# Layer 1 of a two-layer mixture network: rows scattered by token into expert regions, tiles loaded by plain DMA

## The edit

After the change each token of layer 1 is scattered to a place of its own, by 32 indirect DMAs on GpSimd of 128 rows each, into `sorted_rows`: eight regions in DRAM, one per expert, each with space for all tokens. Choices, ranks and places are worked out in four units of eight tiles (`choose_unit`, `rank`, `place_unit`, `weigh_unit`), in between the convolution blocks. A row holds the normalised token, its weight, its number and its residual (258 floats). Rows past the last token of an expert are filled with a row that scatters to nowhere. In the loop a tile is a contiguous block of a region, loaded by SyncE with a plain DMA at an address from `row_tab`; the result is made from `xg` itself, and `kept`, the gather, `src_tab` and `ret_tab` are gone from layer 1. Layer 0's results are fetched to `fetched` (in the space of `xd`) instead of to `ws`. The copies of the first expert weights are on ScalarE in both versions.

```diff
-        rows = [nc.dram_tensor(f"rows{l}", [TOK, ROWS[l]], F32).ap() for l in range(2)]
+        rows = nc.dram_tensor("rows", [TOK, ROW], F32).ap()
+        sorted_rows = nc.dram_tensor("sorted_rows", [E * CAP + P, WIDE], F32).ap()
...
+            def load_rows():
+
+                def step(part, t):
+                    t.wait(sp, ym_ready, UNROLL)
+                    sp.reg_load(at_row[t.u], row_tab[0:1, bass.ds(t.j, 1)])
+                    at = sp.snap(at_row[t.u], min_val=0, max_val=E * CAP)
+                    sp.dma_start(xg[t.u][:, :], sorted_rows[bass.ds(at, P), :]).then_inc(row_loaded[t.u], 16)
+
+                sp.wait_ge(exp_tab_ready, 2)
+                sp.wait_ge(void_filled, 16 * (E + 1))
+                sp.wait_ge(row_scattered, 16 * ALL)
+                schedule(sp, 1, {"load": 0}, step)
...
+            def scatter_rows(k):
+
+                s = k // 2
+                pool.wait_ge(place_ready, k + 1)
+                pool.wait_ge(weight_ready, k + 1)
+                wait_emptied(pool, "CO", s, 2 * (k % 2) + 1)
+                for t in range(UNIT * k, UNIT * k + UNIT):
+                    if t % 4 == 0:
+                        pool.wait_ge(row_normal, t // 4 + 1)
+                    pool.indirect_dma_start(
+                        out=sorted_rows, out_offset=bass.IndirectOffsetOnAxis(ap=place[:, t:t + 1], axis=0),
+                        in_=wide[:, t, :], in_offset=None,
+                        bounds_check=E * CAP - 1, oob_is_err=False).then_inc(row_scattered, 16)
...
-                pool.wait_ge(rows_stored, 16 * HALVES * (1, 3)[l])
-                schedule(pool, l, {"gather": GATHERED, "scatter": 0} if l else {"gather": GATHERED}, step)
+                if l == 0:
+                    pool.wait_ge(rows_stored, 16 * HALVES)
+                schedule(pool, l, {"scatter": 0} if l else {"gather": GATHERED}, step)
...
-                        t.wait_round(pe, xg_loaded)
+                        t.wait_loaded(pe)
...
             convolve(1, 1)
+            rank(1)
             turn_half("CT", 1, "conv", 3)
             turn_back(1, 0)
-            logits(1, 0, 2)
-            logits(1, 0, 3)
+            turn_back(1, 1)
+            for g in (0, 1):
+                turn_tokens(1, 1, g)
+            for g in (0, 1):
+                logits(1, 1, g)
             convolve(1, 2)
-            turn_tokens(1, 1, 0)
-            turn_back(1, 1)
+            rank(2)
+            turn_back(1, 2)
             convolve(1, 3)
-            logits(1, 1, 0)
-            turn_tokens(1, 1, 1)
-            turn_back(1, 2)
-            logits(1, 1, 1)
-            turn_back(1, 3)
             turn_tokens(1, 1, 2)
             logits(1, 1, 2)
+            turn_back(1, 3)
             turn_tokens(1, 1, 3)
             logits(1, 1, 3)
-            invert(1)
+            rank(3)
             mixture(1)
...
-                            ins = v.scalar_tensor_tensor(y[t.u][:, :], p_y[t.r][:, 0:P], wt[t.u][:, 0:1], kept[t.u][:, :], ALU.mult, ALU.add)
+                            ins = v.scalar_tensor_tensor(y[t.u][:, :], p_y[t.r][:, 0:P], xg[t.u][:, P:P + 1], xg[t.u][:, ROW:], ALU.mult, ALU.add)
...
-                        if l:
-                            v.tensor_copy(kept[t.u][:, :], xg[t.u][:, ROW:])
```

More of the change, by code:

```diff
@@ L53 @@
 ROW = P + 2
-ROWS = (ROW, ROW + P)
+WIDE = ROW + P
+CAP = TOK + P
+UNIT = NT // 2
+UNITS = ALL // UNIT
 NOWHERE = 1 << 20
@@ L64 @@
     + [("RT0", 0, 1, "D")] + [("RT0", 0, g, "A") for g in (2, 3)] + [("RT0", 1, g, "A") for g in range(4)]
-    + [("CT", 0, g, "D") for g in range(4)] + [("CO", 0, 0, "D"), ("CO", 0, 1, "D")]
[4 rows of a table removed]
+    + [("CT", 0, g, "D") for g in range(4)] + [("CO", 0, 0, "D"), ("CO", 0, 1, "D"), ("CT", 1, 0, "D")]
[3 rows of a table added]
 )
@@ L150, in program @@
         tab = sb("tab", [P, 5, MOST])
+        region = sb("region", [P, UNITS + 1, E])
+        place = sb("place", [P, ALL], I32)
+        fill_at = sb("fill_at", [P, E], I32)
+        row_tab = sb("row_tab", [P, MOST], I32)
+        void = sb("void", [P, WIDE])
         def pairs_of(xpad, at, n):
@@ L171, in program @@
         exp_tab = sb("exp_tab", [P, 2, MOST], I32)
-        src_tab = sb("src_tab", [P, 2, MOST], I32)
-        ret_tab = sb("ret_tab", [P, 2, MOST], I32)
+        src_tab = sb("src_tab", [P, MOST], I32)
         is_first = sb("is_first", [P, MOST])
-        xg = [sb(f"xg{u}", [P, ROWS[1]]) for u in range(UNROLL)]
-        kept = [sb(f"kept{u}", [P, P]) for u in range(UNROLL)]
+        xg = [sb(f"xg{u}", [P, WIDE]) for u in range(UNROLL)]
         src = [sb(f"src{u}", [P, 1], I32) for u in range(UNROLL)]
@@ L196, in program @@
         p_rank, p_inv = bank[3], bank[4]
+        p_unit = [bank[3][:, (UNIT + 1) * E * k:(UNIT + 1) * E * (k + 1)] for k in range(UNITS)]
         p_conv = bank[4:8]
@@ L226, in program @@
         y_added = sem("y_added")
+        ids_ready, void_ready, void_filled = sem("ids_ready"), sem("void_ready"), sem("void_filled")
+        row_normal, weight_ready, place_ready = sem("row_normal"), sem("weight_ready"), sem("place_ready")
+        fill_ready, row_scattered = sem("fill_ready"), sem("row_scattered")
+        row_loaded = [sem(f"row_loaded{u}") for u in range(UNROLL)]
         conv_done, co_ready = sem("conv_done"), sem("co_ready")
@@ L271, in norm_tiles @@
                 return slice(4 * g, 4 * g + 4)
+            if stage.startswith("row"):
+                return slice(UNIT * int(stage[-1]), UNIT * int(stage[-1]) + UNIT)
             return slice(0, NT) if stage.startswith("ffn") else halves.get(stage[-1], slice(0, NT))
@@ L277, in norm_parts @@
                 return ((3, range(NT)),) if who == "A" else ()
+            if stage.startswith("row"):
+                return ()
             if stage.startswith("conv"):
@@ L287, in program @@
             [("attn0", 0), ("attn1", 0), ("attn", 1)] + [("ffn0", s) for s in range(HALVES)]
-            + [(f"conv{g}", 0) for g in range(4)] + [("conv0", 1), ("conv1", 1), ("ffn1", 0)]
-            + [("conv2", 1), ("conv3", 1), ("ffn1", 1)])}
+            + [(f"conv{g}", 0) for g in range(4)] + [("conv0", 1), ("row0", 0), ("conv1", 1), ("row1", 0)]
+            + [("conv2", 1), ("conv3", 1), ("row0", 1), ("row1", 1)])}
         def space(n):
@@ L295, in space, with source, turned_to, unit @@
                 return int(stage[-1]) % 2
-            return 2 + s if stage == "ffn1" else n % 2
+            return 2 + s if stage.startswith("row") else n % 2
         def last_in_space(n):
-            return max((i for i in NORMS.values() if i < n and space(i) == space(n)), default=None)
-        APPLIED = sorted(NORMS, key=lambda norm: (norm[0] == "ffn1", NORMS[norm]))
+            return max((i for i in NORMS.values() if i < n and space(i) == space(n) < 2), default=None)
         def normal(stage, s):
             if stage.startswith("conv"):
-                return (spare, ws[:, XNC, :, :])[s]
+                return spare
+            if stage.startswith("row"):
+                return wide[:, s * NT:(s + 1) * NT, 0:P]
             return xd[:, s * NT:(s + 1) * NT, 0:P]
+        def source(stage, s):
+            return wide[:, s * NT:(s + 1) * NT, ROW:] if stage.startswith("row") else X[:, s, :, :]
+        def turned_to(l, s, g):
+            if l == 0:
+                return ws[:, RT + s, 4 * g:4 * g + 4, :]
+            if s:
+                return X[:, 0, 4 * g:4 * g + 4, :]
+            return etv[:, g, :, :] if g < 2 else gram[:, 4 * g - 8:4 * g - 4, :]
+        def unit(k):
+            return slice(UNIT * k, UNIT * k + UNIT)
         def parts_before(who, n):
-            norm, = (norm for norm, i in NORMS.items() if i == n)
-            return sum(len(norm_parts(who, stage)) for stage, _ in APPLIED[:APPLIED.index(norm)])
+            return sum(len(norm_parts(who, stage)) for (stage, _), i in NORMS.items() if i < n)
         def wait_normal(eng, stage, s, g):
@@ L350, in __init__, with wait_loaded @@
                 self.round = (uses(0, self.u) if l else 0) + self.i
+            def wait_loaded(self, eng):
+                if self.l:
+                    eng.wait_ge(row_loaded[self.u], 16 * self.i + 16)
+                else:
+                    self.wait_round(eng, xg_loaded)
             def wait(self, eng, semaphore, back=0):
@@ L443, in tokens, with store_rows, fill_regions @@
                 return array.rearrange("(s p t) c -> s p t c", s=HALVES, t=NT)
[L445 to L451, removed]
-                for s in range(HALVES):
-                    sp.dma_start(tokens(rows[l][:, 0:ROW])[s], xd[:, s * NT:(s + 1) * NT, :]).then_inc(rows_stored, 16)
+            def store_rows():
+                wait_all_normal(sp, "ffn0", HALVES - 1)
+                sp.wait_ge(rows_ready, 1)
+                for s in range(HALVES):
+                    sp.dma_start(tokens(rows)[s], xd[:, s * NT:(s + 1) * NT, :]).then_inc(rows_stored, 16)
```

(201 more changed lines are left out.)

160 lines of the change are left out of this document (79 added, 81 removed), and 7 rows, old and new, of the table TURNS.

## The computation

```python
x = x + _L1_conv_ref(_ln_c(x), L1_conv_kernel, L1_conv_bias)
t = _to_tokens(x)
t = t + _L1_ffn_ref(_ln_t(t), L1_ffn_Ws, L1_ffn_bs, L1_ffn_W1, L1_ffn_b1, L1_ffn_W2, L1_ffn_b2)
# with, inside _L1_ffn_ref:
logits = xt @ Ws + bs
probs = jax.nn.softmax(logits, axis=-1)
prob_max = jnp.max(probs, axis=-1)
routes = jnp.argmax(probs, axis=-1)
...
h = jax.nn.gelu(xt @ w1 + bb1, approximate=False)
return h @ w2 + bb2
...
out = jnp.einsum('te,etd->td', onehot, y) * prob_max[:, None]
```

## Where the time went without the edit

| | |
|---|---|
| median of 3 runs | 555.92 us (554.12 to 556.22) |
| the profiled execution | 551.75 us, span 549.9 us |
| busy: TensorE / VectorE / ScalarE / GpSimd | 79% / 51% / 53% / 45% |
| mean granted TensorE clock | 0.874 |
| scatter of results, GpSimd (L548) | 39 times, 1.009 us each |
| transposition of a tile, TensorE (L728) | 110 times, 0.312 us each |
| layer 1's loop, first to last result | 438.96 to 538.27 us |

### Its profile

The page is one execution under the profiler, slowest core; times in us unless marked ns, Lnnn a source line. Parts: engine busy times, 40 slices in busy tenths (PEclk is TensorE's granted clock), DMA queues, the critical chain, the costliest instruction groups (busy, mean ns, idle before and its releaser), DMA issues.

```text
span 549.9 us, 11081 instructions
## 1 busy us (share of the span) xinstructions
PE 436.8 (79%) x2935; PEld 376.7 (69%) x2935; DVE 278.6 (51%) x1054; ACT 289.1 (53%) x714; POOL 248.6 (45%) x263
## 2 busy tenths in 40 slices
PE   3999999364999999999940389789954598999891
PEld 2565869364999998999940266577744477787771
DVE  6966537885344444444423455763456144455440
ACT  4584764941666666666631122241294376766660
POOL 2108100165444455444527777730012477777752
PEclk9999997555899999999985599799955599999996
DMA  6900000030222222222312212277028222222220
GB/s 186 305 2 0 1 1 2 0 155 15 53 66 67 67 67 67 58 69 65 65 41 52 55 52 53 76 171 218 25 52 153 62 62 73 71 76 68 76 49 0
DMA packets 46397, 38.47 MB, mean 70 GB/s; under 512 B 7085, under 2 KB 41146, under 8 KB 46112
## 3 DMA queue, kind: packets, MB, share of 16 engines
q1 hardware_dynamic: 38928, 21.94, 14.6%
q0 software_dynamic: 7440, 16.19, 12.1%
HBM read 24.99 MB, written 13.57 MB: 70 GB/s over the span
## 4 chain that ended last, share of the span: by engine, by line
PE 56%; DMA 13%; DVE 10%; issue 7%; POOL 6%; ACT 5%; POOLq 1%; DVEq 0%; SPq 0%; ACTq 0%
PE bank L744 14%; PE bank L735 12%; PE bank L714 11%; DMA xg<-rows,src 10%; PE bank L594 5%; PE bank L728 3%; PE bank L672 3%; PE bank L638 3%; POOL ws L516 3%; ACT xd L882 2%; DMA rows<-xd 2%; POOL result L548 2%; PE bank L606 1%; PE bank L651 1%; POOL xpad_lo L532 1%
## 5 line engine op out<-in xcount | busy, mean ns | idle before, releaser
L541 POOL DMA_INDIRECT xg<-rows,src x110 | 108.8, 989 | 96.2 <-PE bank L728 44.0
L744 PE MATMUL bank<-ws,hidden 128*128 128x128 f32 x880 | 121.5, 281 | 0.0
L735 PE MATMUL bank<-xgT,hidden 128*128 128x128 f32 x880 | 119.9, 281 | 0.2 <-ACT hidden L988 0.2
L735 PEld LDWEIGHTS bank<-xgT,hidden 128*128 128x128 f32 x880 | 110.4, 197 | 0.7 <-issue 0.7
L744 PEld LDWEIGHTS bank<-ws,hidden 128*128 128x128 f32 x880 | 107.2, 192 | 3.3
L516 POOL DMA_INDIRECT ws<-by_slot,pos_i x64 | 60.5, 946 | 29.2 <-issue 19.2
L988 ACT ACTIVATE hidden<-w 128x512 f32 x110 | 70.1, 638 | 4.9 <-issue 3.2
L532 POOL TENSOR_TENSOR xpad_lo<-xpad_lo,signed_id 128x576 fp32r<-128x576 f32 (+1 forms) x12 | 20.3, 1693 | 106.5 <-DVE xpad_lo L1223 106.5
L1389 DVE TENSOR_SCALAR y<-bank,wt 128x128 f32<-128x128 f32 x71 | 24.9, 351 | 81.6 <-PE bank L744 80.5
L978 ACT ACTIVATE hidden<-bank 128x512 f32<-128x512 f32 x71 | 42.4, 597 | 43.7 <-PE bank L735 43.7
L973 ACT ACTIVATE hidden<-bank,b_cols 128x128 f32<-128x128 f32 x156 | 44.6, 368 | 30.3 <-PE bank L735 30.2
(11 more groups left out here) (167 smaller groups left out, 673.4 us busy)
## 6 DMA issues: line engine op xcount, KB each, us to landing
w<-in_L_ffn_W SPq DMA_DIRECT2D x16, 512.0 KB, 6.1
by_slot<-y SPq DMA_DIRECT2D x71, 64.0 KB
rows<-xd SPq DMA_DIRECT2D x4, 1040.0 KB, 6.8
X<-in_x SPq DMA_DIRECT2D x8, 256.0 KB, 5.4
rows<-X SPq DMA_DIRECT2D x2, 1024.0 KB, 8.2
xg<-rows,src POOLq DMA_INDIRECT x110
ws<-by_slot,pos_i POOLq DMA_INDIRECT x64, 2.5
result<-y,to POOLq DMA_INDIRECT x39, 2.3
```

What stands on the lines that cost most here:

```text
L541: pool.indirect_dma_start(out=xg[t.u][:, 0:ROWS[l]], out_offset=None, in_=rows[l], in_offset=bass.IndirectOffsetOnAxis(ap=src[t.u][:, 0:1] ...
L735: ins = pe.matmul(to_, w1_tile[t.r][:, k * P:(k + 1) * P], xgT[t.r][:, :], start=True, stop=True)
L744: ins = pe.matmul(p_y[t.r][:, 0:P], hT[t.r][:, k * P:(k + 1) * P], w2_tile[t.r][:, k, :], start=(k == 0 and not l), stop=(k == FC - 1))
```

## Timing with the edit

Change in run time: +14.8%.

The changed kernel took 637.34 us (median of 4 runs, 636.45 to 639.19) against 555.93 us (4 runs, 554.12 to 556.22): a ratio of 1.148, 95% interval 1.144 to 1.151. The forecast was 635 us, between 603 and 675. The profiled execution took 636.45 us with a span of 634.5 us, against 549.9 us before: 84.6 us more. The profiled execution of the kernel before, at 551.75 us, was 4.2 us shorter than the median of its runs.

The account below looks back on a forecast made before the run. A serial chain was taken to bound the kernel ahead of layer 1's first tile, GpSimd in the tile loop. 556 us plus 87 for the closed loop less 6 gained ahead gave 637; predicted 635 us, between 603 and 675.

Parts of the forecast that it names:

- the loop closes once per tile: Layer 1's tile loop: each step waits for result, load and transposition, about 5.1 us instead of 2.61; 87 us over 35 steps.
- the clock: Layer 1's loop: TensorE's granted clock may fall and lengthen the loop; only a little counted, inside the range.
- work leaves the chain behind the router: Ahead of layer 1's loop: the row table goes, only the last eight scatters stand behind the router; 9 us gained.
- the new order on TensorE: Between convolutions ahead of layer 1: TensorE waits cost 3 us, leaving 6 us gained of 9.
- the other side: Layer 1: the loop never closes on the load, TensorE sets the pace, about 533 us; chance of faster 0.04.
- a load that lands in next to no time: Layer 1's loop: the way to about 533 us, needing load and issue in some 0.1 us.
- The other 9 us of that sum: Ahead of layer 1's loop: 9 us less, beside 14 us less in the loop, towards about 533 us.

## Review

### Why the prediction was right, and where its terms were not

The main cause of the measured outcome: in the changed kernel a tile's buffer keeps the residual until the result is made, so the load of tile j waits for the result of tile j-4, while TensorE wants tile i+3 transposed ahead of the second product of tile i. This closes a circle through the load in every step. A step of layer 1's loop went from 2.61 to 4.95 us, 88.7 us over 38 steps. With the residual, weight and target copied out early, and everything else as changed, the step was 2.22 us and the kernel took 535.42 us instead of 637.34. With nothing changed but the transposition, moved behind the second product, the step was 2.86 us and the kernel took 559.76 us. With the hold alone put into the kernel before, it took 704.11 instead of 556.08 us.

- Step said: the loop closes once per tile, about 5.1 us for 35 steps, the last three free, 87 us in all. Right. The trace has 5.21 us for 35 steps, then 2.14, 2.14 and 1.43 us for the three tiles with no load to wait for. The whole came to 88.7 us.
- But two sizes inside this step were off and made up for each other. At TensorE's full clock a turn takes 4.52 us (results at 434.78 and 439.30 us), as the load lands in 2.0 to 2.1 us where 2.5 were counted, and the second product with its bias needs 1.3 us where 1.4 were. The other side is the clock, which I had left to the range. Its granted value in the loop was 0.72, and where TensorE runs at 1.2 GHz a turn takes 5.83 us (501.11 to 506.94 us): transposition, bias and product go from about 1.6 to 2.7 us. Against 4.52 us the clock costs (5.21 - 4.52) x 35 = 24 us, an estimate from these turns.
- What TensorE did while its clock fell and rose: in the steps of the loop it stood idle for the load ahead of the transposition, 1.3 to 2.3 us at a time and 1.6 us in the mean. The Trainium skill tells in "TensorE: Matmul & The Clock Gate", section "HAM oscillation — how this bites in real kernels", that DMA waits in each turn of a loop can send the clock down again and again. The trace agrees: 0.72 here, against 1.00 in the two kernels whose steps took 2.22 and 2.86 us.
- Step said: work leaves the chain behind the router, 9 us. Right: from the last logits to the first transposition it took 20.3 instead of 29.9 us, 9.5 us less. In the changed kernel with the early copies this stretch took 21.3 us, with the later transposition 20.6 us, and in the kernel before with the held buffer 31.6 us. The last of the eight scatters begins at 421.61 us and lands 3.69 us later.
- Step said: the new order on TensorE costs 3 us between convolutions, so 6 us are gained ahead of the loop. This is the term that failed. From the last result of layer 0 to the last logits it took 129.7 instead of 120.2 us, 9.5 us more. The other traces say the same: 128.9 us with the early copies and 128.5 us with the later transposition, both in the new order, and 122.8 us in the kernel before with the held buffer. The router of half the second half's tokens now stands between two convolution blocks, and with it a chain over TensorE, VectorE and ScalarE: 8.2 us without a convolution instead of 2.4. The block behind this gap began at the lower clock, with nine products in 4.19 instead of 2.57 us, and took 9.3 instead of 7.2 us. The block ahead of the gap also began at the lower clock, with nine products in 4.19 us, and took 9.6 instead of 7.2 us; but with the old order these nine took 2.56 us in the kernel before and 3.77 us in the one with the held buffer, so this piece is not the order's alone. After the last block 2.9 us came back. With 0.8 us from the first transposition to the first result, the stage gained 0.9 us between the last result of layer 0 and the first of layer 1, and not 6. These pieces are read from traces; no run undid the order, so the share of the order in them is argued and not shown.
- Step said: for the other side the loop must not close, then TensorE sets the pace and the time is about 533 us. For the loop this was right: with the copies put back it did not close, TensorE was busy for 84.45 of 85.00 us at 2.22 us a step, and the loop was 14.9 us shorter than in the kernel before, where 14 were counted. (The shortest step before, named as 2.24 us, was in fact 2.15.) The way there was an earlier free buffer, though, and not a load that lands in next to no time, the only way that was named. The other 9 us of that sum did not come: between the last result of layer 0 and the first of layer 1 this kernel took 157.9 us, the kernel before 157.6. That it took 535.42 us all the same, near 533, is in part luck: the two spans differ by 16.6 us, the medians by 20.5.

The sum was 81 us more by the forecast's terms (87 - 6) and 81.4 us by the medians. That it fits so well is luck in part: 24 us of clock, for which the sum had nothing, were offset by about 19 us of landing, product and handovers taken too long (a turn was counted at 5.06 us and took 4.52 at the full clock, 35 times), and the stage ahead of the loop gave 5 us less than counted. The two spans differ by 84.6 us: 88.7 in the loop, 0.9 back in that stage, and 3.3 back in layer 0, which ended at 278.1 instead of 281.4 us. In the traces of the three other kernels layer 0 ended at 279.3, 280.5 and 281.2 us, so I take no meaning from these 3.3 us. The medians differ by 3 us less than the spans, as the profiled execution of the kernel before was 4.2 us below its median.

### What to carry to other kernels

How far ahead a ring of buffers lets the loads run depends on how long each buffer is held: when a buffer gets a second reader later in the pipeline, write down who must free it before whom, and add up the circle from the wait for the free buffer back to it. Here copies on VectorE, 0.20 us for the residual and 0.13 us for the weight, on an engine with room to spare, bought 2.7 us a tile. If the circle can't be opened, look at the order on the engine in it: here the transposition moved behind the second product let the same circle close over two steps, 2.86 instead of 4.95 us.

### What the runs showed of the hardware

- A plain load of 129 KB at an address from a register landed 2.0 to 2.3 us after its issue in the changed kernel, 2.1 us in the median; in front of it SyncE took 0.47 to 0.55 us from the end of the result, in the turns read. The Trainium skill gives in "DMA: Bandwidth & Descriptors", section "Anatomy of one DMA — SWDGE (gpsimd) path", about 2 us that don't depend on the size, and on top a time that grows with the bytes, for DMAs issued by GpSimd; the loads issued by SyncE here come to about the same.
- In the kernel before with the buffer held, an indirect gather, with a scatter issued right behind it on GpSimd, reached the transposition 2.90 us after its start in the median of 35 tiles, and 4.05 us at most. In the kernel before, the landings in the chain of waits took 2.73 to 3.67 us, so the spread is there too. What makes some gathers longer was not tried.
- The loss by TensorE's clock is not in proportion to its idle time. The changed kernel with the transposition moved behind the second product left TensorE idle for 15.7 of 109.0 us of its loop and had a granted clock of 1.00; the changed kernel left it idle for 57.4 of 189.0 us and had 0.72; the kernel before with the buffer held, 91.5 of 248.1 us and 0.55.
